# q and k of a windowed attention with tokens on the partitions, and their norms by Newton steps on VectorE

## The edit

In the two window stages q and k are produced with tokens on the partitions (two products of 128x512 each, as v was). VectorE multiplies them straight out of PSUM with cosine and sine tables, which now carry the scale vectors as well; GpSimd adds the two parts and applies the norm of the keys. The norm of the queries goes into the scale of Exp. The squares are summed by one reduction, and the inverse roots are a bit-level first guess and three Newton steps, eleven small VectorE instructions a window. Keys and queries are then transposed. The mask is added by VectorE together with the maxima (eight instructions a window in place of four). The second half of the softmax's normalisation moves to GpSimd. In the mixing stage GpSimd multiplies the tables with the scale vectors.

```diff
+        t1q, t2q, t1k, t2k, xq, xk = (s.sb(n, [P, HID]) for n in "t1q t2q t1k t2k xq xk".split())
+        sq = s.sb("sq", [P, 2, HID])
+        n2, tn = (s.sb(n, [P, 2 * HEADS]) for n in ("n2", "tn"))
+        rn = s.sb("rn", [P, 2, 2 * HEADS])
...
+                def keys(b):
+                    pool.wait_ge(s_rdk, kb(b) + 1)
+                    pool.tensor_tensor(t1k[:, :], t1k[:, :], t2k[:, :], ALU.add).then_inc(s_ak, 1)
+                    pool.wait_ge(s_ak, kb(b) + 1)
+                    pool.wait_ge(s_nt, roots(b))
+                    pool.wait_ge(s_tk, kb(b))
+                    pool.tensor_tensor(heads(xk[:, :]), heads(t1k[:, :]), per_head(rn[:, b % 2, HEADS:]), ALU.mult).then_inc(s_nrk, 1)
+                def queries(b):
+                    pool.wait_ge(s_rdq, b + 1)
+                    pool.wait_ge(s_tq, b)
+                    pool.tensor_tensor(xq[:, :], t1q[:, :], t2q[:, :], ALU.add).then_inc(s_aq, 1)
+                def normalise(a, r):
+                    pool.wait_ge(s_rc, upto(a, NJ, 2 * r + 2))
+                    pool.tensor_tensor(pr[:, r, 1, :, :], pr[:, r, 1, :, :],
+                                       sm[:, r, 1, :].rearrange("p (m o) -> p m o", o=1).to_broadcast([P, MH, KW]),
+                                       ALU.mult).then_inc(s_prp, 1)
+                if halo:
+                    keys(-1)
+                queries(0)
+                keys(0)
+                for a in range(NA):
+                    n, more = a + 1, a + 1 < NA
+                    normalise(a, 0)
+                    if more:
+                        keys(n)
+                    normalise(a, 1)
+                    if more:
+                        queries(n)
...
+                def project(p_x, w_x, b, sem):
                     for k in range(DK):
+                        ins = pe.matmul(p_x[:, :], tokens(b, k), w_x[:, k, :], start=(k == 0), stop=(k == DK - 1))
+                    ins.then_inc(sem, 1)
...
+                def turn(bank, x, sem):
+                    for m in range(4):
+                        ins = pe.transpose(bank[:, m * P:(m + 1) * P], x[:, m * P:(m + 1) * P], g["ident"][:, :])
+                    ins.then_inc(sem, 1)
...
+                def turn_keys(b):
+                    pe.wait_ge(s_nrk, kb(b) + 1)
+                    pe.wait_ge(s_ke, kb(b))
+                    if b > 0:
+                        pe.wait_ge(s_ta, upto(b - 1, RN, 1))
+                    turn(p_t[1], xk, s_tk)
...
+                if halo:
+                    project_k(-1)
+                    project_v(-1)
+                project_q(0)
+                project_k(0)
+                if halo:
+                    turn_keys(-1)
+                project_v(0)
+                turn_keys(0)
+                turn_queries(0)
+                scores(0, 0)
+                for a in range(NA):
+                    n, more = a + 1, a + 1 < NA
+                    if more:
+                        project_k(n)
+                    scores(a, 1)
                     if more:
                         project_q(n)
+                    turn_weights(a, 0)
+                    turn_weights(a, 1)
                     if more:
                         project_v(n)
+                    values(a, 0)
+                    turn_weights(a, 2)
+                    if more:
+                        turn_keys(n)
+                    turn_weights(a, 3)
+                    values(a, 1)
+                    if more:
+                        turn_queries(n)
+                    output(a, more)
                     if more:
                         scores(n, 0)
...
+                        act.activation(pr[:, r, e, mi, :], sc[:, r, e, mi, :], ACT.Exp, bias=nm[:, r, e, mi:mi + 1],
+                                       scale=rn[:, a % 2, h:h + 1], accum_out=sm[:, r, e, mi:mi + 1]).then_inc(s_ex, 1)
...
...
+                for a in range(NA):
+                    n, more = a + 1, a + 1 < NA
+                    exps(a, 0, 0)
+                    exps(a, 0, 1)
+                    if more:
+                        square_k(n)
+                    exps(a, 1, 0)
+                    if more:
+                        square_q(n)
+                    exps(a, 1, 1)
+                    turned(a, 1)
                     if more:
                         value_copy(n)
+                    turned(a, 3)
+                    act.wait_ge(s_o, upto(a, NJ, NJ))
+                    act.wait_ge(s_wo, a)
+                    act.activation(os_[:, :, :].rearrange("p m n -> p (m n)"), p_o[:, :], ACT.Copy).then_inc(s_oe, 1)
+                    if more:
+                        query_copy(n)
...
+                half = DH // 2
+                def rotate_own(b, p_x, t1, at):
+                    dve.tensor_tensor(heads(t1[:, :]), heads(p_x[:, :]), turn_table(b, at).to_broadcast([P, HEADS, DH]), ALU.mult)
+                def rotate_low(b, p_x, t2, at):
+                    dve.tensor_tensor(heads(t2[:, :])[:, :, 0:half], heads(p_x[:, :])[:, :, half:],
+                                      turn_table(b, at + 1)[:, :, 0:half].to_broadcast([P, HEADS, half]), ALU.mult)
+                def rotate_high(b, p_x, t2, at, sem):
+                    dve.tensor_tensor(heads(t2[:, :])[:, :, half:], heads(p_x[:, :])[:, :, 0:half],
+                                      turn_table(b, at + 1)[:, :, half:].to_broadcast([P, HEADS, half]), ALU.mult).then_inc(sem, 1)
+                def rotate_k(b):
+                    dve.wait_ge(s_sk, kb(b) + 1)
+                    dve.wait_ge(s_nrk, kb(b))
+                    rotate_own(b, p_k, t1k, 2)
+                    rotate_low(b, p_k, t2k, 2)
+                    rotate_high(b, p_k, t2k, 2, s_rdk)
...
+                def sums(b):
+                    which = slice(1, 2) if b < 0 else slice(0, 2)
+                    dve.wait_ge(s_sk, kb(b) + 1)
+                    dve.wait_ge(s_sq, max(0, b + 1))
+                    dve.wait_ge(s_nt, roots(b) - N_ROOT)
+                    dve.tensor_reduce(n2[:, which.start * HEADS:], sq[:, which, :].rearrange("p x (h d) -> p (x h) d", d=DH), AX_X, ALU.add).then_inc(s_ss, 1)
+                def root(b, first, last):
+                    of = slice(HEADS if b < 0 else 0, 2 * HEADS)
+                    n, t, y = n2[:, of], tn[:, of], rn[:, b % 2, of]
+                    for x in range(first, last):
+                        dve.wait_ge(s_nt, N_ROOT * kb(b) + x)
+                        if x == 0:
+                            dve.wait_ge(s_ss, kb(b) + 1)
+                            ins = dve.tensor_scalar(n, n, NORM2_MIN, None, ALU.max)
+                        elif x == 1:
+                            if b > 1:
+                                dve.wait_ge(s_ex, upto(b - 1, NE, 0))
+                            if kb(b) > 1:
+                                dve.wait_ge(s_nrk, kb(b) - 1)
+                            ins = dve.tensor_scalar(y.bitcast(I32), n.bitcast(I32), -0.5, ROOT_GUESS, ALU.mult, ALU.add)
+                        elif x % 3 == 2:
+                            ins = dve.tensor_tensor(t, y, y, ALU.mult)
+                        elif x % 3 == 0:
+                            ins = dve.scalar_tensor_tensor(t, t, -0.5, n, ALU.mult, ALU.mult)
+                        else:
+                            ins = dve.scalar_tensor_tensor(y, t, 1.5, y, ALU.add, ALU.mult)
+                        ins.then_inc(s_nt, 1)
+                def key_copy(b):
+                    dve.wait_ge(s_tk, kb(b) + 1)
+                    dve.wait_ge(s_sc, NJ * max(0, b))
+                    dve.tensor_copy(kt[:, :, b % 2, :], p_t[1][:, :].rearrange("p (m n) -> p m n", m=HM)).then_inc(s_ke, 1)
+                def maxima(a, r):
+                    mk = mask[:, 3 if a % 2 else 2 if a else 1 - halo, :]
                     for e in range(2):
                         j = 2 * r + e
+                        dve.wait_ge(s_sc, upto(a, NJ, j + 1))
+                        dve.wait_ge(s_ex, max(0, upto(a - 1, NE, (j + 1) * MH)))
+                        for mi in range(MH):
+                            dve.tensor_tensor_reduce(sc[:, r, e, mi, :], p_s[e][:, mi * KW:(mi + 1) * KW], mk, 1.0, -3.0e38, ALU.add, ALU.max,
+                                                     mx[:, r, e, mi:mi + 1]).then_inc(s_tt, 1)
+                        dve.wait_ge(s_tt, upto(a, NE, (j + 1) * MH))
+                        if j == 0:
+                            dve.wait_ge(s_nt, roots(a))
+                        mine = rn[:, a % 2, 2 * r * MH + e:2 * (r + 1) * MH:2]
+                        dve.scalar_tensor_tensor(nm[:, r, e, :], mx[:, r, e, :], -1.0, mine, ALU.mult, ALU.mult).then_inc(s_mx, 1)
...
+                for a in range(NA):
+                    n, more = a + 1, a + 1 < NA
+                    inverse(a, 0, 0)
+                    normalise(a, 0)
+                    inverse(a, 0, 1)
+                    if more:
+                        rotate_k(n)
+                    maxima(a, 1)
+                    if more:
```

(144 more changed lines are left out.)

279 lines of the change are left out of this document (85 added, 194 removed).

## The computation

```python
qkv = shift_token(x) @ wqkv                 # 256 -> 3 x 512, 8 heads of 64
q = l2norm(q) * qs;  k = l2norm(k) * ksc    # norm over the 64 of a head
q = q * cos * scale + rotate_half(q) * sin * scale
k = k * cos / scale + rotate_half(k) * sin / scale
sim = einsum(8.0 * q, k)                    # windows of 128 queries, 256 keys: own and previous window
attn = softmax(where((i < j) | (i > j + 128) | (j == -1), -max, sim))
x = x + (attn @ v) @ wo
h = layernorm(shift_token(x)) * lg + lb
a, g = split(h @ w1 + b1);  x = x + (a * gelu(g)) @ w2 + b2
```

## The kernel as it stood

| | |
|---|---|
| time, median of 3 runs (lowest to highest) | 982.37 us (981.03 to 1015.57) |
| span of the profiled execution, slowest core | 1008.6 us |
| busy over that span: PE, DVE, ACT, POOL | 819.2, 455.8, 395.8, 98.8 us |
| granted clock, mean of the slowest core | 0.842 |
| first window stage, mask product, 128x512 bf16 | 380 ns each |
| four transposes of 128x128 | 0.60 to 0.66 us |
| product 128x512 for v, pair (one f32 product shows as two records) | 1.0 us |
| sum to Z, DVE 128x256 with one operand in PSUM | 422 ns |
| a Copy of 128x512 from PSUM on ACT | 590 ns |
| Exp of 128x256 and the read of its sum, ACT | 472 and 203 ns |
| ACT table loads in the first window stage | 12 of 1283 ns |
| busy PE, 760 to 820 us (mlp stage of the first layer) | 51.84 of 60 us at clock 0.78 |

### One profiled run, no edit

One profiled execution on the slowest core, in us unless ns is written; L12 is line 12 of the kernel. 1 busy time (PEld: TensorE's weight loads), 2 busy tenths in 40 slices (PEclk: granted clock), 3 DMA queues, 4 the chain that ended last, 5 costly groups with the idle time before them and its releaser, 6 DMA issues. The chain is left out here.

```text
span 1008.6 us, 12258 instructions; the slowest of 8 cores (965.6 to 1008.6 us)
## 1 busy us (share of the span) xinstructions
PE 819.2 (81%) x4376; PEld 504.1 (50%) x4376; DVE 455.8 (45%) x1019; ACT 395.8 (39%) x844; POOL 98.8 (10%) x113
## 2 busy tenths in 40 slices
PE   4797389999976899878977383889977978999697
PEld 2383134443323777755545131556645655665464
DVE  1537556774223445653075534266642214455122
ACT  2320044446643333421232343566733325555231
POOL 0005000000000000000000000343300023222000
PEclk9965578889997899876999887899997877888787
DMA  7358900000030000001000070500000000000000
GB/s 217 105 146 149 248 12 3 1 2 3 1 126 1 1 1 1 1 2 42 1 1 1 24 227 4 174 2 1 1 1 1 0 1 1 1 1 1 1 1 26
DMA packets 29515, 38.55 MB, mean 38 GB/s; under 512 B 5080, under 2 KB 20056, under 8 KB 29328
## 3 DMA queue, kind: packets, MB, share of 16 engines
q1 hardware_dynamic: 29456, 37.78, 14.0%
HBM read 31.75 MB, written 5.92 MB: 37 GB/s over the span
## 5 line engine op out<-in xcount | busy, mean ns | idle before, releaser
L774 ACT ACTIVATE ca_pt<-ca_p_s 128x512 f32<-128x512 f32 (+3 forms) x192 | 79.7, 494 | 112.9 <-PE ca_p_s L686 94.7
L790 DVE TENSOR_REDUCE ca_mp<-ca_p 128x1 f32<-128x512 f32 (+3 forms) x152 | 80.5, 558 | 44.3 <-PE ca_p L664 22.0
L664 PE MATMUL ca_p<-ca_ks,ca_qs 96*128 96x512 bf16 (+3 forms) x152 | 56.5, 393 | 20.2 <-issue 14.2
L683 PE MATMUL ca_p_s<-ca_qs,ca_ks 99*128 99x512 bf16 (+3 forms) x192 | 55.8, 362 | 2.3 <-DMA ca_qs<-ca_mt 2.1
L1547 ACT ACTIVATE lo_pr<-lo_p_s,lo_nm 128x256 f32<-128x256 f32 x80 | 36.9, 473 | 35.8 <-DVE lo_nm L1615 35.8
L664 PEld LDWEIGHTS ca_p<-ca_ks,ca_qs 96*128 96x128 bf16 x152 | 15.7, 107 | 62.8 <-issue 32.6
L695 PE MATMUL ca_p_o<-ca_pt,ca_vg 128*32 128x512 f32 (+3 forms) x384 | 44.8, 542 | 0.7 <-DVE ca_osb L813 0.7
L1615 DVE TENSOR_REDUCE lo_nm<-lo_p_s 128x2 f32<-128x512 f32 x40 | 25.8, 686 | 33.6 <-PE lo_p_s L1430 33.5
L2171 DVE SCALAR_TENSOR_TENSOR ml_hh<-ml_p_a,g_ml_vec,ml_ge 128x320 f32<-128x320 f32 x24 | 13.2, 551 | 59.0 <-ACT ml_ge L2138 59.0
L1386 PE MATMUL lo_p_q<-lo_gx,g_lo_wq 128*128 128x128 f32 x176 | 27.2, 319 | 15.2 <-POOL lo_gx L1362 15.2
L2138 ACT ACTIVATE ml_ge<-ml_p_g,g_ml_vec 128x320 f32<-128x320 f32 x24 | 12.7, 527 | 64.4 <-PE ml_p_g L2102 64.4
(11 more groups left out here) (329 smaller groups left out, 1755.2 us busy)
## 6 DMA issues: line engine op xcount, KB each, us to landing
part_dram<-sp_part SPq DMA_DIRECT2D x12, 256.0 KB, 3.0
g_ml_w<-in_mlp_w_dram SPq DMA_DIRECT2D x2, 1536.0 KB, 14.2
ca_qs<-part_dram SPq DMA_DIRECT2D x18, 128.0 KB, 9.5
ca_ks<-part_dram SPq DMA_DIRECT2D x18, 128.0 KB, 10.0
v_dram<-sp_v SPq DMA_DIRECT2D x2, 1024.0 KB, 5.3
g_wmod<-in_wmod_dram SPq DMA_DIRECT2D x1, 1536.0 KB, 11.5
ca_vg<-v_dram SPq DMA_DIRECT2D x3, 512.0 KB, 12.7
g_tab<-in_tab_dram SPq DMA_DIRECT2D x1, 1536.0 KB, 12.1
```

Of the source, the lines that this page charges most:

```text
L664: ins = pe.matmul(bank[:, 0:c1 - c0], qs[r][0:R0, j, t * P:(t + 1) * P], ks[r][0:R0, j, c0:c1], start=True, stop=not diag)
L683: ins = pe.matmul(p_s[j][:, c0:512], ks[u][0:R0 + 3, j, kt * P:(kt + 1) * P], qs[u][0:R0 + 3, j, n * 512 + c0:(n + 1) * 512], start=True, ...
L774: act.activation(pt[:, st % 2, j, c0:512], p_s[j][:, c0:512], ACT.Exp).then_inc(s_ex, 1)
L790: dve.tensor_reduce(mp[:, t, c, j:j + 1], bank[:, 0:c1 - c0], AX_X, ALU.max).then_inc(s_mx[n % 2], 1)
```

## A guess before measuring

TensorE was taken to bound the window stages before, a badly overlapping chain after. Periods +20 and +5 us, prologues about -4, table products hidden or a few us, perhaps some mlp clock: about +24 us, 1006 us, between 962 and 1030.

## On the chip

Run time went up by 4.7%.

The changed kernel takes 1024.65 us (median of 4 runs, 1023.94 to 1028.18) against 981.7 us before in the same comparison: 1.0468 times as long, 95% interval 1.0443 to 1.0493. The profiled execution has a span of 1026.4 us.

What follows compares the result with a forecast made beforehand.

Steps and rivals of the forecast that it cites:

- Four periods in the second layer cost +5 us: Second window stage: each period goes from 22.7 us to near 24, 4 x 1.3 = +5 us.
- Four periods in the first layer cost +20 us: First window stage: each period goes from 19.1 us to near 24, 4 x 4.9 = +20 us.
- Shorter prologues give back 4 us: Start of the window stages: the shorter prologues save about 4 us.
- The last windows: Last window of each window stage: the prediction named no cost or gain for it.
- TensorE is the bound before and loses about 5 us a period, to about 16: Window stages: TensorE is busy 19.35 of 20 us, loses about 5 us a period and would need about 16.
- VectorE works about 15.5 us from the scores' end to the last root: Each window period: VectorE works from maxima through query rotation, about 15.5 us with short waits, until the last root.
- Behind the last root GpSimd, transposes, copies, values, output and scores follow each other, about 9 us: Each window period, after the last root: a serial chain of about 9 us with VectorE mostly idle.
- GpSimd's table products are hidden or cost a few us: Mixing stage: GpSimd's products for the tables are hidden or cost a few us.
- The mlp stages gain a little clock: Mlp stages behind the window stages: a less loaded TensorE may be granted a little more clock; no size given.
- The rival, chains that overlap until the period follows TensorE's 16 to 17 us: Window stages: 8 x 3.5 to 4 us saved with the prologues, about 948 us; faster by over 2% had chance 0.2.

## Afterwards

### Why the prediction was right in direction and too small

The main cause of the measured outcome: the change takes work off TensorE, which was the full engine (18.41 of a period of 19.07 us busy), and lets a dependent chain VectorE, GpSimd, TensorE, ScalarE, TensorE set the period instead. The period of a window rose from 19.07 to 25.5 us though no engine is busy for more than 19.2 us of it. Of the 6.4 us, 3.2 went when the eleven steps of the inverse roots were put in one piece on VectorE and idle TensorE was filled with useless products (kernel 1.0259 times before in place of 1.0468), and 1.9 more when the Newton steps were left out (1.0056). The last 1.3 us no run took apart.

The prediction priced a window stage as a prologue up to the first maxima, four periods from maxima to maxima, and a last window. By the same cut, on core 0 of either trace (before, one of four cores that were granted 0.95 in the second window stage, where the other four had 0.76 to 0.81):

| us | first layer, before | after | second layer, before | after |
|---|---|---|---|---|
| up to the first maxima | 31.93 | 24.66 | 19.10 | 18.62 |
| four periods | 75.09 | 101.84 | 75.62 | 102.47 |
| last window | 18.08 | 18.36 | 16.74 | 20.81 |

- *Four periods in the second layer cost +5 us.* This is the step that failed. It took 22.7 us as the period before, worked out from instruction counts on a core that was granted 0.81 there. Even that core's period was 21.93 us, and on core 0 and its three like it was 19.07 us in both layers:

```profile
876.06 1.29 DVE L1615 TENSOR_REDUCE lo_nm<-lo_p_s 128x2 f32<-128x512 f32 x2 [1.79 <-PE lo_p_s L1430]
...
895.12 1.29 DVE L1615 TENSOR_REDUCE lo_nm<-lo_p_s 128x2 f32<-128x512 f32 x2 [1.79 <-PE lo_p_s L1430]
```

  So the four periods cost +26.9 us and not +5. A clock that the old kernel did not suffer from on half of the cores was booked as a property of it: four times 22.7 against the 75.6 us of the table is 15 us.
- *Four periods in the first layer cost +20 us.* Too small: +26.8 us. The period was put near 24 us and was 25.5. That the whole stage came out at +19.7 us is luck, as the prologue gave back 7.3 us.
- *Shorter prologues give back 4 us.* More: 7.3 us in the first layer and 0.5 in the second, 7.8 together.
- *The last windows* had been left at their old length. They cost +0.3 and +4.1 us; the second had a granted clock of 0.67.
- *TensorE is the bound before and loses about 5 us a period, to about 16.* Right about the bound. The two numbers don't go together (18.4 - 5 is 13.4), and neither is quite right: at clock 1.00, with the Newton steps left out, TensorE was busy 15.17 us of 20.40, so it lost 3.2 us.
- *VectorE works about 15.5 us from the scores' end to the last root.* The last root ended 15.0 us after the scores. But VectorE was busy 13.3 us in the whole period (12.2 before) and not 15.5: the estimate was too high in work, and right in length because of waits that it priced low. That is in part luck.
- *Behind the last root GpSimd, transposes, copies, values, output and scores follow each other, about 9 us.* Right in kind, 11.0 us in the period shown. Too small because it took TensorE's durations at full clock: with the clock near 0.5 the second values took 1.98 us for 1.1 and the output 3.34 for 2.0. With TensorE kept busy by useless products the window stages took 19.3 us less. That a less busy TensorE is granted a lower clock inside the stage was not in the sum at all; only a gain behind the stage was.
- *GpSimd's table products are hidden or cost a few us.* They are hidden: on core 5 they ran from 597.65 us for 6.83 us, and the mixing stage ended later, with an update at 609.82. The named terms 20 + 5 - 4 give +21 us; the 3 us that are left to +24 can only stand for these products, which cost nothing.
- *The mlp stages gain a little clock.* Right: 56.7 to 54.1 and 55.4 to 52.8 us, 5.2 us together.
- *The rival, chains that overlap until the period follows TensorE's 16 to 17 us,* did not come about; even without the Newton steps and at full clock the period stayed at 20.4 us.

The sum as measured is thus +26.8 and +26.9 for the periods, -7.8 for the prologues, +4.4 for the last windows and -5.2 for the mlp stages, +45 us in place of +24. Of the 21 us between the two, 15 are the second layer's period before, read from a core that was granted 0.81. The periods after, 25.5 us and not 24, add more, which the prologues and the mlp stages take back in part.

### What to carry to other kernels

When work is taken off the full engine, write down the chain that the new work forms across engines for one period, in each engine's own order, before counting busy time: here a saving of 3.2 us a window on TensorE cost 6.4 us. Small dependent instructions are priced by where they stand: eleven of 0.17 us took 2.3 us from the first start to the last end in one piece, and 5.1 us scattered between large ones. Look at the clock of the engine that waits for them as well: with TensorE at full clock the scattering cost at most 0.8 us of the period, without it up to 1.9. And read a baseline on all cores: if they differ in one stage, take the undisturbed ones.

### What the runs showed of the hardware

- TensorE's granted clock fell from 1.00 to about 0.5 within a period whose two longest idle parts on that engine were only 3.14 and 2.46 us long, and was back at 1.00 as the next window began. With five useless products of 128x512 a window it was 1.00 or 0.93 over the full periods on six of the eight cores in either stage and 0.81 on the other two, and the kernel's two window stages got 19.3 us shorter. The Trainium skill, "TensorE: Matmul & The Clock Gate", section "Loop structure matters more than you think", says that the loop nest decides whether products run at the fast level. The runs agree, with waits for VectorE and GpSimd here: with the eleven root steps only put in one piece on VectorE, the clock of three full periods rose from 0.79, 0.80 and 0.79 to 0.85, 0.79 and 0.85.
- A VectorE product of 128x512 with both operands in SBUF took 0.69 us alone and 1.01 us when it began while GpSimd's scaling of the keys (705.89 to 706.93 us) was running, in the run with the roots in one piece:

```profile
705.89 1.04 POOL L1370 TENSOR_TENSOR lo_xk<-lo_t1k,lo_rn 128x512 f32<-128x512 f32 x1 [5.62 <-issue]
...
706.47 1.01 DVE L1676 TENSOR_TENSOR lo_pr<-lo_pr,lo_sm 128x512 f32<-128x512 f32 x1
```

  The Trainium skill, "SBUF — State Buffer", section "SBUF: two separate sides", describes the port pair of the two engines as held by one of them for a whole instruction. The pair of rows agrees roughly: the product took 0.32 us more than alone, and GpSimd still had 0.46 us to run. A closer pair is in every full period of the changed kernel, where the small product ended 0.02 us after GpSimd's addition and the one behind it took 0.16 us:

```profile
708.86 1.27 POOL L1366 TENSOR_TENSOR lo_t1k<-lo_t1k,lo_t2k 128x512 f32<-128x512 f32 x1 [0.63 <-DVE lo_t2k L1601]
...
709.50 0.65 DVE L1668 SCALAR_TENSOR_TENSOR lo_nm<-lo_mx,lo_rn 128x2 f32<-128x2 f32 x1
...
710.87 0.16 DVE L1668 SCALAR_TENSOR_TENSOR lo_nm<-lo_mx,lo_rn 128x2 f32<-128x2 f32 x1
```

- Exp of 128x256 took 472 ns before, with its input in PSUM and an immediate scale, and 589 ns after, with its input in SBUF and a scale per partition. Which of the two costs the 117 ns was not tried.
